# A new instruction order for the middle and the tail of an eight-core four-block network, and gate products moved from VectorE to GpSimd in two of four expert units

### What is the reference?

```python
x = ffn(ln(x...))          # two layers: sliding-window attention (8 heads of 64, window 64, rotary
                           #   positions, normalised q and k), then a gated MLP; residuals inside
x = x + attn(ln(x))        # 8 heads of 128 with learned relative positions:
#   attn     = einsum('bnqd,bnkd->bnqk', Q + rel_embed_bias, K)
#   attn_pos = relative_shift(einsum('bnqd,nkd->bnqk', Q + rel_pos_bias, rel_k))
#   a        = softmax(attn + attn_pos);  out = a @ V;  out @ w_out + b_out
x = ffn(ln(x))             # the two layers again
x = x + moe(ln(x))         # router: top 8 of 64 experts; each up (128->64), silu, down (64->128)
x = x + ssm(ln(x))         # conv of 4 taps, then per state n of 16: h = dA_t*h + dB_t*x_t
x = x + moe(ln(x))
```

### Which lines change?

All five strings of the stream and of the tail are replaced; the set of steps in them is the same. On TensorE, 14 steps of sequence 0's attention now stand before the first step of sequence 1's (5 before), most of them between the MLP steps of pass 3, and the last 12 steps (2 before) of sequence 1's attention stand alone or between ten projections of pass 4 (and one step of its scores), which stood behind all attention steps before. In the tail, `experts_1` and `final_0` get `beside_scan=True`, and then GpSimd computes all 16 of their gate products; before, VectorE computed every third (5 of 16), as it still does in `experts_0` and `final_1`.

```diff
--- before.py
+++ after.py
@@ -454,10 +454,9 @@
     PER_LOAD = 2
     LOADS = ROUNDS // PER_LOAD
 
-    @staticmethod
-    def gated_by_vector(p):
-
-        return p % 3 == 2
+    def gated_by_vector(self, p):
+
+        return not self.beside_scan and p % 3 == 2
 
     def wait_gated(self, queue, rounds):
 
@@ -467,8 +466,8 @@
             queue.wait_ge(self.gated_v, by_vector)
 
 
-    def __init__(self, nc, b, sem, carve, seq, weight_rows, ups, sum_bank, after, earlier=None):
-        self.nc, self.b, self.weight_rows, self.sum_bank = nc, b, weight_rows, sum_bank
+    def __init__(self, nc, b, sem, carve, seq, weight_rows, ups, sum_bank, after, earlier=None, beside_scan=False):
+        self.nc, self.b, self.weight_rows, self.sum_bank, self.beside_scan = nc, b, weight_rows, sum_bank, beside_scan
         self.after, self.before, self.banks_free = after, None, None
         self.x = b.x[:, seq * SEQ:(seq + 1) * SEQ]
         (self.affinity, self.negated, self.chain, self.routed, self.turned, self.copied, self.stored) = (
@@ -928,7 +927,7 @@
     def add_experts(self, seq):
         self.spaces[seq] = self.carve.at
         self.units[f"experts_{seq}"] = Experts(self.nc, self.b, self.named(f"experts_{seq}"), self.carve, seq, self.A["weight_rows"][0, seq],
-                                               (6, 7), 4 + seq, (self.b.x_ready, GROUP_SEQS + seq + 1))
+                                               (6, 7), 4 + seq, (self.b.x_ready, GROUP_SEQS + seq + 1), beside_scan=seq == 1)
 
     def add_others(self):
         nc, b, A, units = self.nc, self.b, self.A, self.units
@@ -942,7 +941,7 @@
             again = Carve(b)
             again.at = self.spaces[seq]
             final = units[f"final_{seq}"] = Experts(nc, b, self.named(f"final_{seq}"), again, seq, A["weight_rows"][1, seq],
-                                                    (6, 7), sum_bank, (scan.done, 1), scan.norm)
+                                                    (6, 7), sum_bank, (scan.done, 1), scan.norm, beside_scan=seq == 0)
             units[f"store_{seq}"] = Store(b, seq, self.dst, (final.done, 1), self.rows_out)
         order = [units[n] for n in ("experts_0", "experts_1", "final_0", "final_1")]
         for before, after in zip(order, order[1:]):
@@ -1763,20 +1762,20 @@
 
 
 STREAM_ORDER = {
-    "tensor": "PPPPPWWPWWPPWWSPPPPSWTSPTPVTPWWTWPPTPWSTVVPPMSMMSTMTMMTMVTPPWWTWPTPPVWVPMPPMSMPMMPTMSMTSWPPTWVPPTWPWTPTPPVVSMPPMSMTMSTMTMTVMTVTVMAAMMAMMAMMAaAaAaaAAaaaAaaAAaAaAAAaaaAAaAaaAaaAaAAaAaaAAaAAaaAaaAAAAaaaaAaAaaAaAAaAAaAaaaAaAaAaAAaaPPPPPPPPSPPPSPSTPTPVTPTPTVTPVPPSMPSMMSTMMTMTMTVPPTVTPVPPMPPPMSMPMPMMMTSPPTSPTVPTPVTPPTPVSMPPMSMTSTMMMTMVTEEVTEETVMEMMEEMMEEMEM",
...
+    "tensor": "PPPPWWPWPPWWPWPSPPSPPWTWPTWSPTWPWVPPTSPTVPTSVTMTSTMMTVMMTMTMVVPPWWWPPWPMMPMPPMSMPPMMSPWPWTSPTPTPWTVWVPPPTPSPTSVTMTSTMTMVMVMTMTMVAAMAAMAAAMAMAMAAMAAMAaAAaAAAAaAAaaaaAAaAAaAAaaAaAaAaAaAaaAaaaAaAaaAAaaaAaAaAaaAAaAaaAaAaaaPaPaPaaPaPaaPPPaSPPaSPPTTPSTPTPVPTVTPPVSPPMSMMTSMTMMTMTPVPTVTPPPVMPMMPPMMPMSPMSPPTSPTPTVTPTPVPTPVSPMPSMMTSMMTMTMVTEEVTEETVMEEMMEMMEEMEM",
...
 }
 
 
 TAIL_ORDER = {
-    "tensor": "eEEeEEeeEEEeEEEEEeeEESSeSeeSSSeSSeeSSeeSeSeeSeSeeSeSeeSsSsSSssSsSSsSSsSsFFFsFsFFsFssFFssFsFsFsssFsFFssssFsffFffFFfFFFffffffFffffFfffffffff",
...
+    "tensor": "eEEeEEeEeEEeEEEEEeeEESSeSeeSSSSeeeSSSeeSSeeSeSeSSeeSeeeSsSssSSssSSsSSSsFFsFsFsFFsFssFssFsFssFFsFsssFsFssFsffFfFFfFfFFffffffFffffFfffffffff",
...
 }
 
 
```

More of the change, by code:

```diff
@@ L1765 @@
 STREAM_ORDER = {
-    "tensor": "PPPPPWWPWWPPWWSPPPPSWTSPTPVTPWWTWPPTPWSTVVPPMSMMSTMTMMTMVTPPWWTWPTPPVWVPMPPMSMPMMPTMSMTSWPPTWVPPTWPWTPTPPVVSMPPMSMTMSTMTMTVMTVTVMAAMMAMMAMMAaAaAaaAAaaaAaaAAaAaAAAaaaAAaAaaAaaAaAAaAaaAAaAAaaAaaAAAAaaaaAaAaaAaAAaAAaAaaaAaAaAaAAaaPPPPPPPPSPPPSPSTPTPVTPTPTVTPVPPSMPSMMSTMMTMTMTVPPTVTPVPPMPPPMSMPMPMMMTSPPTSPTVPTPVTPPTPVSMPPMSMTSTMMMTMVTEEVTEETVMEMMEEMMEEMEM",
-    "scalar": "PPPNPPWWNPWWPPWWPPSSPSPTSPTNHWPTWPSTSWPWPPNTWTHSPPSMSMSTMTMMTSTHSPPWTPWNTPWPWHPPPMNMSSMPMPTMSTPSTPWSPWPHNSTPTWPTPPWNHSPPSMMSSTMTTMMSHSTTTHAMAMAMMAMaAAaaAaaAaAaAaaAAaAaaAAaAaaAAaaaAaAAaAaAaAaAaaAAaaAaAAaaPPPNPPPPPNPPSPSPTSTSPNTPPHSTSPTTNPPHPSPSMSMSTMMTMTSTSPHPTTPHNPPPPPMNMSMPMPMSTPSPTSPTSHNTPSPTPPTPNHSPPSMSMTSMTMMTSHTESETTEHMMEEEEMEMEEM",
@@ L1768 @@
-    "vector": "PPRPPRPPSSSISIPPIRISPPSIPRISPSUMSSIUMIUIMUMIMSMSUIUIPPRPPPMRSSPMIMMIMSSMIEPSIPRISPIPPRPSSMUISUISMUUIMISSMUMIUIMMAMMMMMaAAaAAaAaaaAAAaaAAaaaAAaAaaAAAaaAaaAAaAaAaAaaAaAaAaAaPRPPPPRPSSSSIPIPIRISPPSIRIPPSSMUSISUIUMIUMMIMSMSUIUIPPRPPPMRSPMSMIMMMSSIPIPISRISPPIPRPSSMUISUISUMUIIMMMSMSUIUIEEEEMMEEEMMEEMM",
-    "gpsimd": "EEPEPWESSESSPSSPSSSSSSPPSSSSSSPPSSSSSSPPSSSSPSSPSSSSSSPPSSSSSPSPSSSSSSEEEEE",
-    "sync": "AAAAaaaaAaAAaAaAaAaAaaAAaaAAaaAa",
+    "tensor": "PPPPWWPWPPWWPWPSPPSPPWTWPTWSPTWPWVPPTSPTVPTSVTMTSTMMTVMMTMTMVVPPWWWPPWPMMPMPPMSMPPMMSPWPWTSPTPTPWTVWVPPPTPSPTSVTMTSTMTMVMVMTMTMVAAMAAMAAAMAMAMAAMAAMAaAAaAAAAaAAaaaaAAaAAaAAaaAaAaAaAaAaaAaaaAaAaaAAaaaAaAaAaaAAaAaaAaAaaaPaPaPaaPaPaaPPPaSPPaSPPTTPSTPTPVPTVTPPVSPPMSMMTSMTMMTMTPVPTVTPPPVMPMMPPMMPMSPMSPPTSPTPTVTPTPVPTPVSPMPSMMTSMMTMTMVTEEVTEETVMEEMMEMMEEMEM",
@@ new lines @@
+    "scalar": "PPNPPWPWPWWNPPWWPPPSPSWTPNSTWPWPSSTNPWHPPSTPWTSPTSHSTSTMTSMTSMMHTMTPPHWWPNPWWPMNMPPPMPMPMSSPPWSSTPTNPPTWWSTHSPNPPTPWPSTSHSSTTTMSMTSHMMTMTAHAAAAMAAMAAMMAMAAAaAAaAaaaAaaAAaaAaAAaaaAAaaaAaaAaAaaAaaAaAaaaPPPNPaPNPPPaPPaSSPTPSSPTTNSPPSTHPTNTPPHPSPSMSMSTMTMMTSSTPHPTTPNPPHPMMPNMPPMMPSSPSPTSPTPTNSTHSPTPPTPNHPSPSMSMTSMMTMTSHTESETEETHMEMEEMMEEEM",
+    "vector": "PPREPPPRPSSPSISRIPPIPSRIIPSPSISUISSUIUIUMSISMUIUIMMMMPRPPPRMPMPMSSMMMSISIPRIPPISPRISPPISSUISUSIUIUMISSUMIUIMMMMAMMAMAAMAMMAAAAaAAaAAAaAaaAAaaaAaaaAAaAaaAAAaAaAaaAaaaPPRaaPaPaRPaPSSaISSIPRIIPSPISPIRPPSSMUSIUSIMUIUIMMMSMSUIUIPPRPPRMPMPMMMSSMSSIIPIPIRSPISPIPRPSSMUISSUMIUUIMMIMSMSUIUIEEEEMMEEMMEEEMM",
@@ L1771 @@
+    "gpsimd": "PEEEEPWSSSPSSPESSSSSSSPPSSSSPSPSSSSSSSPPSSSSSPSPSSSSSSPPSSSSSPSPSSSSSSEEEEE",
+    "sync": "AAAAAAAAaAaaAAaaAaaAaaAAaAaaaaaa",
 }
 TAIL_ORDER = {
-    "tensor": "eEEeEEeeEEEeEEEEEeeEESSeSeeSSSeSSeeSSeeSeSeeSeSeeSeSeeSsSsSSssSsSSsSSsSsFFFsFsFFsFssFFssFsFsFsssFsFFssssFsffFffFFfFFFffffffFffffFfffffffff",
-    "scalar": "eEEeEEeEEEEEeEEeEeeSSeSeeSeSSSSeeSSeeSeeSeSSeeSeSeSSssSSSssSssFssFFFsFsFssFsFssFsFsFsFssFsFsFFffFfFFFffFFfffffffffffffffff",
-    "vector": "EEeeEeEEeEEEeEEEESEEeeESSeSeeSSSeSeSeSSSSeSeSeSSFeSSefSeSSeSeSSeseeSSeSSSSsSSssSSSSSsSsSsssFsFFsFssssFssssFsssFsFssFssFssFssssFsssssFsFsfFfFFffFFFFFFffffffffffFffffffffff",
@@ L1778 @@
-    "gpsimd": "ESEeSFeesFEEfseSEesSFEEEEfEEfeSSfeeeSeSeeeSSeeeSSeSeeFFeSeSSsSssSSSSsSSsssssfFFFssFsFFsssFssFssFsFFFFFFFffffffffffffffff",
-    "sync": "SeEEEEFEeeESessEEeeseFsefSSSeefFSSeSSSefeeeSeeSFSeSSsSssFsFfFsFsFsssFssFFsFFFFFFfffffffffffffOfo",
+    "tensor": "eEEeEEeEeEEeEEEEEeeEESSeSeeSSSSeeeSSSeeSSeeSeSeSSeeSeeeSsSssSSssSSsSSSsFFsFsFsFFsFssFssFsFssFFsFsssFsFssFsffFfFFfFfFFffffffFffffFfffffffff",
+    "scalar": "eEEeEEEeEeEeEEEEEeeSSeSeeSSSeSeSSeSeSeSeSeeSSeSeeSeSSsSsSssSsssFsFFFFssFssssFFssFsFsFsFssFsFFFffFffFFFfFFfffffffffffffffff",
@@ L1780 @@
+    "vector": "fsESeEeEeEEeEEFEeEEEEEEEeeSSeSeeSSSeSSeSeSSSeSSeSSeSSeSSeSSeSSeSeSSeeeSeSSSsSssSSSSSsSsSsssFsFFsFssssFssssssFssFssFssFssFssFssssFsssFsFsFffFFffFFFFfffFFfffffffffffFffffff",
+    "gpsimd": "EffSSfSefessfssssEEFsFFFFSESEeSeSeEEEEEEeeeeeeSeeSSeeSeSeSSeeSeeSSSSSSSSsssssFssFsFsFsFsFssFsFssFFFFFFFFffffffffffffffff",
+    "sync": "effeEfSfSSSSsssssEEFFEEEeeEEeeeeFSeSSSeeSeeeeSSFeeSSeSSsFssssssFsssFFsFFFFFFFFFFffffffffffffffOo",
 }
```

### What does the profiler show before the change?

How to read it: one execution, slowest core, us unless ns; L and a number is a source line. 1 busy time by engine, 2 the same in 40 slices (tenths; PEclk the granted TensorE clock), 3 DMA queues, 4 the chain that set the end, 5 groups by cost and what they waited for, 6 DMA issues and landing times. The chain is left out here.

```text
span 594.6 us, 8117 instructions; the slowest of 8 cores (587.8 to 594.6 us)
## 1 busy us (share of the span) xinstructions
PE 504.9 (85%) x2560; PEld 336.0 (57%) x2560; DVE 386.3 (65%) x1024; ACT 344.3 (58%) x790; POOL 186.3 (31%) x174
## 2 busy tenths in 40 slices
PE   5899998987899997687989877899699776988897
PEld 1277666765446665245655655666475333655685
DVE  0667685774225547777777854274798989986443
ACT  1388777776665554386878674535754734534232
POOL 0155332341000000244324321233166413763343
PEclk7799998999999999799999999799989875989899
DMA  8750000000135562800000004346336122542453
GB/s 172 220 186 1 0 2 2 1 1 1 40 104 159 144 162 68 247 1 1 2 0 1 2 2 96 82 96 125 72 107 106 36 72 46 136 106 54 96 140 87
DMA packets 32026, 44.24 MB, mean 74 GB/s; under 512 B 3120, under 2 KB 28688, under 8 KB 31728
## 3 DMA queue, kind: packets, MB, share of 16 engines
q1 hardware_dynamic: 31408, 42.78, 28.6%
q10 hardware_dynamic: 576, 0.95, 0.9%
HBM read 37.92 MB, written 5.80 MB: 74 GB/s over the span
## 5 line engine op out<-in xcount | busy, mean ns | idle before, releaser
L573 POOL TENSOR_TENSOR work<-work 128x512 f32<-128x512 f32 x44 | 55.6, 1269 | 92.6 <-DVE work L635 66.5
L557 ACT ACTIVATE work<-psum 128x512 f32<-128x512 f32 (+1 forms) x68 | 39.3, 582 | 72.9 <-PE psum L529 69.2
L529 PE MATMUL psum<-work,w_up 128*128 128x256 f32 x256 | 71.4, 406 | 5.5 <-DVE work L635 4.8
L1548 POOL TENSOR_TENSOR work<-work 128x384 f32<-128x384 f32 (+1 forms) x48 | 43.1, 900 | 99.7 <-DVE work L1541 99.5
L537 PE MATMUL psum<-work,w_down 128*128 128x256 f32 x256 | 69.4, 396 | 4.4 <-POOL work L573 3.6
L635 DVE SCALAR_TENSOR_TENSOR work<-work,psum 128x512 f32<-128x512 f32 (+1 forms) x68 | 45.0, 666 | 35.1 <-ACT work L557 34.3
L529 PEld LDWEIGHTS psum<-work,w_up 128*128 128x128 f32 x256 | 50.7, 203 | 23.2 <-DVE work L635 8.1
L1301 PE MATMUL psum<-wqkv,xn 128*128 128x512 f32 x96 | 52.8, 657 | 10.1 <-DVE work L1344 9.5
L537 PEld LDWEIGHTS psum<-work,w_down 128*128 128x128 f32 x256 | 48.9, 197 | 17.7 <-POOL work L573 8.2
L1390 POOL TENSOR_TENSOR work<-work 128x512 f32<-128x512 f32 x16 | 20.8, 1301 | 111.5 <-DVE work L1344 111.5
L1490 ACT ACTIVATE work<-work 128x192 f32<-128x192 f32 (+1 forms) x128 | 49.5, 421 | 5.6 <-DVE work L1511 5.4
(11 more groups left out here) (207 smaller groups left out, 1048.5 us busy)
## 6 DMA issues: line engine op xcount, KB each, us to landing
work<-expert_weight_rows SPq DMA_DIRECT2D x64, 256.0 KB, 4.4
position_scores<-w_up SPq DMA_DIRECT2D x16, 320.0 KB, 2.7
work<-position_scores SPq DMA_DIRECT2D x32, 128.0 KB, 3.3
w_up<-in_up_weights SPq DMA_DIRECT2D x1, 2048.0 KB, 9.5
w_down<-in_down_weights SPq DMA_DIRECT2D x1, 2048.0 KB, 16.0
mix<-in_mix_weights SPq DMA_DIRECT2D x2, 789.0 KB, 10.6
qk<-state_readout_rows SPq DMA_DIRECT2D x2, 512.0 KB, 6.0
spare<-state_readout_rows SPq DMA_DIRECT2D x2, 512.0 KB, 4.9
```

Of the source, the lines that this page charges most:

```text
L529: ins = nc.tensor.matmul(up[:, n * SEQ:(n + 1) * SEQ], b.w_up[:, pair * 128:(pair + 1) * 128], self.xn, start=True, stop=True)
L557: nc.scalar.activation(part(self.tanh_h[p % self.TURNS]), part(self.ups[p % self.TURNS]), ACT.Tanh, scale=0.5).then_inc(self.tanh, 1)
L573: return queue.tensor_tensor(h, h, self.weights[load % 2][:, p % self.PER_LOAD], ALU.mult)
L1548: pool.tensor_tensor(probs, probs, self.sums_of(i, m).unsqueeze(2).broadcast_to([128, len(heads), n]), ALU.mult).then_inc(self.normalised, 1)
```

### What were the times without the change?

| | |
|---|---|
| median of 3 runs (range) | 592.84 us (591.37 to 597.59) |
| the profiled execution's own time | 596.53 us |
| its span on the slowest core (others) | 594.6 us (587.8 to 591.6) |
| TensorE busy | 504.9 us, 85% |
| VectorE busy | 386.3 us, 65% |
| ScalarE busy | 344.3 us, 58% |
| GpSimd busy | 186.3 us, 31% |
| mean granted TensorE clock, slowest core | 0.945 |

### Did it help?

New time over old: 0.9733, so faster.

The changed kernel takes 578.51 us (median of 4 runs, 576.25 to 579.84) against 593.8 us of the kernel before in the same comparison: ratio 0.9733, 95% interval 0.9671 to 0.9795, about 15 us. The profiled execution took 576.25 us, its slowest core 574.2 us (core 1), the fastest 567.9 us.

A forecast was written before the change was run, and what follows sets the result against it. TensorE was taken to limit the attention, and VectorE, with TensorE right behind, the tail beside the scans. From 592.8 us, 6.5 us at the attention's end and 2.5 us in the tail came off: about 584 us, range 574 to 595.

The forecast's parts named there:

- The end of the attention: Behind the attention, ten projections of pass 4 fill sequence 1's last waits: 60% of 11 us, 6.5 us gained.
- The term of the clock: Matmuls after TensorE's idle stretch behind the attention: 8.07 us would take about 5.7 us at full clock, another 2.3 us.
- The idle term: TensorE idle between 225 and 255 us, behind the attention: 1.45, 5.39 and 1.93 us, 8.8 us together.
- The price of the lead: At the attention's end, sequence 1's last heads, alone, show their own chain of softmax steps again, costing about 1 us.
- The passes whose order merely changed: Passes of the stream that are only reordered: worth 3 us either way, not counted in the sum.
- The tail: Beside the scans, ten of VectorE's twenty gate products move to GpSimd; TensorE's load lets through 2.5 us in all.
- The slower way that the prediction named: GpSimd's gate products delay matmuls down by 12.7 us and the attention's end gains nothing: about 605 us; slower, chance 0.13.
- the 6.9 us that the median of 0.693 us gave: In the tail, ten gate products leave VectorE at a median of 0.693 us each, relieving it of 6.9 us.

### Why was the prediction right in sign and too small?

- **The main cause.** The change gained 15 us by the runs and 17.3 us in the two traces. About 8 of the 17.3 us come from filling the end of the attention. Before, both sequences ended their attention together (their last results 0.9 us apart), and the projections of the next pass found an empty TensorE. Now sequence 0 ends 22 us ahead, and ten projections of pass 4 run between the last steps of sequence 1. With those steps held back behind the attention and all else kept, the kernel takes 593.03 us instead of 578.51 us. This shows that the stream's gain stands on the filling, and that the lead of sequence 0 alone does not give it.
- **The end of the attention: 6.5 us were predicted, 8.0 us came, by another mixture.** The prediction took 8.8 us of idle TensorE and 2.3 us of slow clock and counted on 60% of both, so 5.3 and 1.4 us, rounded down in sum. From inside the attention to the end of pass 4 (72.5 us before, 64.5 us now, the same number of matmuls) TensorE's idle time fell from 14.2 to 10.0 us and its busy time from 58.6 to 54.5 us, 4.2 and 4.1 us. The mechanism was right. The term of the clock was the one too small: the lower level was granted for 6.8 us of this stretch before and not at all now, which by half speed explains 3.4 of the 4.1 us. The idle term was too large, so the sum is nearer than its terms, and that is luck. Against the order with the projections held back, which lost more than the kernel before, the filling is worth 14.0 us, 6.5 us of idle time and 7.5 us of matmuls made longer by the lower clock. Filling a hole pays twice: for the idle time, and for the half-speed stretch behind it.
- **The price of the lead: about 1 us was assumed, and it shows only without the filling.** With sequence 0 ahead and nothing to fill the end, the same stretch took 78.5 us against 72.5 us before, 6.0 us more. The lead pays only through what it lets others fill.
- **The passes whose order merely changed: put at 3 us either way and at nothing in the sum, and 2.9 us came.** From TensorE's 300th to its 1100th matmul, that is from the first passes into the attention, the time fell from 149.2 to 146.3 us. All but 0.6 us of it is TensorE's busy time; its lower clock level shows for 6.8 us there before and not at all now. This gain is there with the projections held back too, so the filling is not its cause; which part of the new order is was not tried. Passes 5 to 7 gave next to nothing, 84.7 us against 85.3 us.
- **The tail: 2.5 us were predicted, 6.8 us came in the traces (5.6 us by the runs), and the reasoning lacked a condition.** The prediction treated the relief of VectorE as the gain, cut down by TensorE's load, whatever the order. The runs show that the relief needs the order: with the gate products on GpSimd but the tail's strings of before, the tail grew from 214.6 to 221.5 us, and the kernel took 590.99 us against 584.14 us with the old split and the same stream. The new strings without the move left the tail at 213.5 us. Both together gave 208.2 us, so with the strings made for it the move is worth 5.3 us, twice the predicted term. The strings say where GpSimd, TensorE and SyncE meet the products: in the old ones, on the core read, three products stood bunched behind a scan product for which GpSimd waited 10.41 us, TensorE's matmul down waited for them 3.0 us, and the scan's own matmuls stood behind it.
- **The slower way that the prediction named was a real one, in both its halves.** It said that late gate products on GpSimd could hold up TensorE's matmuls down, for 12.7 us; with the old strings the move did cost 6.9 us of the tail, and such a wait is part of it. It said too that sequence 1 alone could wait at the end of the attention with nothing gained; with the projections held back that came, at a loss of 6.0 us in that stretch. The new strings avoid the first by placing gate products ahead of and between the scan's, and the second by the projections.
- **VectorE was relieved of more than the 6.9 us that the median of 0.693 us gave.** Its busy time fell from 386.0 to 376.2 us (medians of the cores), 9.8 us for ten products, because many of those beside a busy GpSimd last longer (up to 1.84 us). A median of a group with several lengths is not its price.

### What carries over to other kernels?

Where two equal streams of work end together, let one run ahead so that its successor fills the other's end; price the gain as the idle time plus the slow clock behind it, and expect the lead by itself to cost time. When work moves to another in-order engine, the places in that engine's order, in that of the matmuls that consume it and in that of the queue that loads for it must move with it; the same move lost 6.9 us with old places and gained 5.3 us with new ones. Test a change of two parts with each alone before giving either the credit, and compare the stages of two orders by the work done and not by a mark that the new order has moved.

### What did the runs show of the hardware?

TensorE's clock fell to the lower of its two levels (1.2 instead of 2.4 GHz) in stretches behind partly idle ones, not only behind long standstills. In the kernel before, the engine was busy for 4.61 of 10 us and the next 10 us had a mean granted clock of 0.71; with the projections held back on core 7, 10 us with 6.54 us busy were followed by a mean of 0.60. In the changed kernel the clock stayed at 1.00 through stretches of 10 us with 7.25 to 8.01 us busy on core 1, and through one with 6.51 us on core 0, so the busy share of such a stretch does not by itself tell what the clock does. The Trainium skill, page "TensorE: Matmul & The Clock Gate", section "HAM oscillation — how this bites in real kernels", describes a kernel whose waits between short bursts of matmuls bring the clock down, so that each next burst starts slow. The traces agree: with the projections held back, which leaves the last steps of the attention waiting, about 17 us went at the lower level, against none in the same 664 matmuls of the changed kernel.

VectorE's product of two SBUF tiles has no single price: beside an idle GpSimd it lasts 0.69 us, and beside GpSimd's products up to 1.84 us. In the kernel before, over all eight cores, the 95 gate products of VectorE that started while GpSimd was idle took 0.691 to 0.694 us; of the 65 that started during a GpSimd product, 44 took 0.75 to 1.84 us. The sooner after GpSimd's start one began, the longer it lasted: its own time and that delay add up to about 1.8 us (1.73 us at 0.09 us, 1.21 us at 0.60 us, 0.78 us at 1.04 us), and the 21 that began 1.13 us or more into GpSimd's 1.27 us took 0.69 us. Two of core 0, and what GpSimd ran at the time (start, duration):

```profile
440.24 0.69 DVE L573 TENSOR_TENSOR work<-work 128x512 f32<-128x512 f32 x1
...
446.46 1.84 DVE L573 TENSOR_TENSOR work<-work 128x512 f32<-128x512 f32 x1
```

```profile
442.79 2.51 POOL L573 TENSOR_TENSOR work<-work 128x512 f32<-128x512 f32 x2 [2.69 <-DVE work L635]
445.25 1.28 POOL L808 TENSOR_TENSOR rel_k<-rel_k,qk 128x512 f32<-128x512 f32 x1
446.48 1.27 POOL L808 TENSOR_TENSOR rel_k<-rel_k,spare 128x512 f32<-128x512 f32 x1
```

GpSimd's products (lines 573 and 808) keep 1.26 to 1.30 us all the while, so here VectorE is the one that waits. In the stream of the same trace it can be GpSimd: of its 128 products of line 1394, the 82 that took 1.37 to 1.56 us all began while a VectorE product of two SBUF tiles (line 1380 or 1385) was running, and the other 46 took 1.04 to 1.05 us. The Trainium skill, page "GPSIMD Engine Reference", section "8. Key points", says that GpSimd shares its SBUF interfaces with VectorE and that they contend when a VectorE instruction has two SBUF inputs. The trace agrees: the gate product has two SBUF inputs, and the drive product, which reads one of its inputs from PSUM, stays at 0.69 to 0.70 us.
